# Attention and mixture-of-experts layer in fp32 parts: a second input buffer, earlier statistics of x, and another order of the value and expert products

**Trace summary.** The page is one execution under the profiler, slowest core; times in us unless marked ns, Lnnn a source line. Parts: engine busy times, 40 slices in busy tenths (PEclk is TensorE's granted clock), DMA queues, the critical chain, the costliest instruction groups (busy, mean ns, idle before and its releaser), DMA issues.

```text
span 1273.5 us, 29626 instructions
## 1 busy us (share of the span) xinstructions
PE 1188.7 (93%) x10176; PEld 1102.2 (87%) x10176; DVE 1057.6 (83%) x3593; ACT 747.8 (59%) x1733; POOL 540.2 (42%) x477
## 2 busy tenths in 40 slices
PE   3699999999999999999999999999999999999996
PEld 2589988898988889988889988889988889988886
DVE  3688888898888888888888888888888888888875
ACT  3566555666655666655666655666655666655652
POOL 3244444444444444444444444344444344444332
PEclk9699999999999999999999999999999999999999
DMA  5000000000000000000000000000000000000000
GB/s 147 12 13 21 21 21 9 13 21 21 21 20 10 12 21 21 21 21 11 12 21 20 21 21 18 5 21 21 21 21 21 2 21 21 21 21 21 2 10 17
DMA packets 28228, 25.86 MB, mean 20 GB/s; under 512 B 6640, under 2 KB 27536, under 8 KB 28080
## 3 DMA queue, kind: packets, MB, share of 16 engines
q1 hardware_dynamic: 27744, 23.83, 5.9%
q0 software_dynamic: 336, 0.14, 0.2%
HBM read 15.57 MB, written 8.39 MB: 19 GB/s over the span
## 4 chain that ended last, share of the span: by engine, by line
PE 46%; issue 25%; DVE 11%; POOL 9%; ACT 8%; DMA 1%; ACTq 0%; POOLq 0%; DVEq 0%
POOL hid_lo L1177 6%; PE up_ps L261 4%; PE attn_ps L261 4%; PE attn_ps L371 4%; PE up_ps L263 4%; PE down_ps L261 4%; PE up_ps L262 4%; PE attn_ps L262 4%; PE attn_ps L263 3%; ACT probs L617 3%; PE down_ps L263 3%; PE down_ps L262 3%; ACT relu_sb L657 2%; POOL rstd L1134 2%; PE attn_ps L310 2%
## 5 line engine op out<-in xcount | busy, mean ns | idle before, releaser
L1177 POOL TENSOR_TENSOR hid_lo<-relu,hid_hi 128x512 fp32r<-128x512 f32 x192 | 247.6, 1289 | 321.3 <-DVE hid_hi L984 321.3
L261 PE MATMUL down_ps<-down_hi,hid_hi 128*128 128x256 f32 x768 | 230.2, 300 | 44.2 <-DVE acc L999 38.7
L261 PE MATMUL up_ps<-x_hi,up_hi 128*128 128x256 f32 x768 | 225.3, 293 | 1.4 <-ACT x_hi L646 1.2
L999 DVE SCALAR_TENSOR_TENSOR acc<-down_ps,route_w,acc 128x256 f32<-128x256 f32 x512 | 217.3, 474 | 3.7 <-PE down_ps L263 2.8
L263 PE MATMUL down_ps<-down_hi,hid_lo 128*128 128x256 f32 x768 | 217.4, 283 | 0.0
L262 PE MATMUL down_ps<-down_lo,hid_hi 128*128 128x256 f32 x768 | 216.7, 282 | 0.0
L262 PE MATMUL up_ps<-x_lo,up_hi 128*128 128x256 f32 x768 | 214.2, 279 | 0.0
L263 PE MATMUL up_ps<-x_hi,up_lo 128*128 128x256 f32 x768 | 214.1, 279 | 0.0
L617 ACT ACTIVATE probs<-masked,neg_max,q_scale 128x333 f32<-128x333 f32 x256 | 168.9, 661 | 63.9 <-DVE neg_max L839 63.9
L261 PEld LDWEIGHTS down_ps<-down_hi,hid_hi 128*128 128x128 f32 x768 | 146.0, 190 | 56.4 <-issue 56.4
L657 ACT ACTIVATE relu_sb<-up_ps 128x512 f32<-128x512 f32 x192 | 113.1, 589 | 110.9 <-PE up_ps L263 110.8
(11 more groups left out here) (147 smaller groups left out, 2867.1 us busy)
## 6 DMA issues: line engine op xcount, KB each, us to landing
x_in<-in_x SPq DMA_DIRECT2D x32, 256.0 KB, 2.7
out<-acc SPq DMA_DIRECT2D x32, 256.0 KB, 2.2
c_in<-in_ctx SPq DMA_DIRECT2D x32, 77.0 KB
up_stage<-in_up_t SPq DMA_DIRECT2D x1, 1536.0 KB, 12.7
down_stage<-in_down_t SPq DMA_DIRECT2D x1, 1536.0 KB, 15.8
mask_in<-in_mask SPq DMA_DIRECT2D x32, 9.6 KB, 2.8
w_stage<-in_w_kv SPq DMA_DIRECT2D x1, 512.0 KB, 5.7
w_stage<-in_w_q SPq DMA_DIRECT2D x1, 256.0 KB, 5.1
```

The costliest lines, as they stand in the source:

```text
L261: nc.tensor.matmul(out_ap, s_hi, m_hi, start=first, stop=False)
L999: nc.vector.scalar_tensor_tensor(acc[:, t, :], down_ps[:, (e + 1) % 2, t * D:(t + 1) * D], route_w[:, t, e:e + 1], acc[:, t, :], ALU.mult, ...
L1177: nc.gpsimd.tensor_tensor(hid_lo[:, p % HID_RING, :], relu2[:, p % 2, :], hid_hi[:, p % HID_RING, :], ALU.subtract).then_inc(hid_lo_done, 1)
```

**Timings so far.**

| | before |
|---|---|
| time, median of 3 runs | 1275.27 us (1273.66 to 1275.74) |
| profiled execution: time, span | 1275.34 us, 1273.5 us |
| mean granted TensorE clock | 0.989 of full speed |
| TensorE matmul busy | 1188.7 us (93%) |
| VectorE busy | 1057.6 us (83%) |
| ScalarE busy | 747.8 us (59%) |
| GpSimd busy | 540.2 us (42%) |
| chain that ended last, by engine | PE 46%; issue 25%; DVE 11%; POOL 9%; ACT 8% |

**Computes.**

```python
x = x + xattn(ctx, layernorm(x), mask)   # keys and values: context rows and the normed x rows (333), 4 heads of 64
x = x + ffn(layernorm(x))                # 8 experts (128 wide, top 2) and a shared one (512 wide), relu squared

# xattn(x=ctx, latents=layernorm(x), mask)
xn, ln = layernorm(x) * g_x + b_x, layernorm(latents) * g_l + b_l
q, kv = ln @ W_q, concat([xn @ W_kv, ln @ W_kv])
q, k = rmsnorm(q) * gamma_q / 8, rmsnorm(k) * gamma_k
out = softmax(where(mask, q @ k.T, -max)) @ v @ W_out + b_out

# ffn
routed = sum over e of w[e] * relu(x @ up[e].T) ** 2 @ down[e].T   # w: sigmoid router, group of experts, top 2
shared = relu(x @ shared_up.T) ** 2 @ shared_down.T
```

**Modification.** x and the context rows get a second buffer (in the staging memory of the projection weights, free once their parts are made), and an item is loaded two steps ahead. VectorE takes the statistics of item b+1 ahead of the masks of item b's scores, the conversion of the context mask becomes a function of its own behind the second maximum, and x is normalized ahead of expert 0's addition and not between those of experts 0 and 1. GpSimd takes the reciprocal root after the first hidden low part instead of after the fourth. On TensorE all four value products run in one visit after `spread_inverse`, with expert 5's product behind them; pair 5's up product runs ahead of expert 2's product, and the transposes of the next item ahead of expert 3's. VectorE scales the attention output ahead of expert 5's addition.

```diff
@@ -83,8 +83,10 @@
...
-        x_in = sb("x_in", [P, T, D])
-        c_in = sb("c_in", [C, D])
+        x_first = sb("x_first", [P, T, D])
+        c_first = sb("c_first", [C, D])
+        x_in = (x_first[:], w_stage[:, 0, 0:T * D].rearrange("p (t d) -> p t d", d=D))
+        c_in = (c_first[:], w_stage[0:C, 1, 0:D])
         mask_in = sb("mask_in", [P, C], U8)
         mask_row = sb("mask_row", [P, KEYS])
...
@@ -162,7 +164,8 @@
...
         hid_lo = sb("hid_lo", [P, HID_RING, 2 * S], F32R)
         acc = sb("acc", [P, T, D])
-        carrier = sb("carrier", [P, 1 + FT * T])
+        CARRY1 = 1 + FT * T
+        carrier = sb("carrier", [P, CARRY1 + 1])
...
@@ -174,7 +177,9 @@
...
         weights_in, up_in, down_in = sem("weights_in"), sem("up_in"), sem("down_in")
         vectors_in = sem("vectors_in")
-        x_loaded, c_loaded, mask_loaded = sem("x_loaded"), sem("c_loaded"), sem("mask_loaded")
+        x_loaded = (sem("x_loaded_even"), sem("x_loaded_odd"))
+        c_loaded = (sem("c_loaded_even"), sem("c_loaded_odd"))
+        mask_loaded = sem("mask_loaded")
         stored = sem("stored")
...
@@ -220,35 +225,44 @@
...
         @block.sync
         def _(sp):
-            def load(b, first):
-                if not first:
-                    sp.wait_ge(x_hat_done, b)
-                    sp.wait_ge(x_res_done, b)
+            def load(b):
+                if b == 1:
+                    sp.wait_ge(w_lo_done, 1)
+                elif b > 1:
+                    sp.wait_ge(x_hat_done, b - 1)
+                    sp.wait_ge(x_res_done, b - 1)
+                sp.dma_start(x_in[b % 2], x[b].rearrange("(t p) d -> p t d", p=P)).then_inc(x_loaded[b % 2], DMA)
+                sp.dma_start(c_in[b % 2], ctx_in[b]).then_inc(c_loaded[b % 2], DMA)
+
+            def load_mask(b):
+                if b > 0:
                     sp.wait_ge(mask_done, b)
-                sp.dma_start(x_in[:], x[b].rearrange("(t p) d -> p t d", p=P)).then_inc(x_loaded, DMA)
-                sp.dma_start(c_in[:], ctx_in[b]).then_inc(c_loaded, DMA)
                 sp.dma_start(mask_in[:], mask[b].partition_broadcast(P)).then_inc(mask_loaded, DMA)
...
                 sp.dma_start(out[b].rearrange("(t p) d -> p t d", p=P), acc[:]).then_inc(stored, DMA)
-            load(0, True)
+            load(0)
+            load_mask(0)
             sp.dma_start(w_stage[:, :, 0:D], w_q.rearrange("(k p) n -> p k n", p=P)).then_inc(weights_in, DMA)
             sp.dma_start(w_stage[:, :, D:3 * D], w_kv.rearrange("(k p) n -> p k n", p=P)).then_inc(weights_in, DMA)
...
             sp.dma_start(up_stage[:], up_t.rearrange("(k p) n -> p k n", p=P)).then_inc(up_in, DMA)
             sp.dma_start(down_stage[:], down_t.rearrange("(f p) n -> p f n", p=P)).then_inc(down_in, DMA)
-            load(1, False)
+            load(1)
+            load_mask(1)
             def step(b, experts, following):
-                if following and not (isinstance(b, int) and b == 0):
-                    load(b + 1, False)
-                if experts:
-                    store(b - 1)
+                if b > 1:
+                    store(b - 2)
+                if b + 2 < B:
+                    load(b + 2)
+                    load_mask(b + 2)
             steps(step)
+            store(B - 2)
             store(B - 1)
             sp.wait_ge(stored, B * DMA)
...
@@ -506,22 +520,22 @@
...
                 ffn("up", 4)
                 ffn("down", 1)
-                probs_times_v(b, 0)
-                probs_times_v(b, 1)
                 transpose_probs(b, 4)
                 transpose_probs(b, 5)
                 transpose_probs(b, 6)
+                ffn("up", 5)
                 ffn("down", 2)
-                ffn("up", 5)
+                if following:
+                    transpose_ln(b + 1, experts)
                 ffn("down", 3)
-                if following:
-                    transpose_ln(b + 1, experts)
                 transpose_probs(b, 7)
                 ffn("down", 4)
-                ffn("down", 5)
                 spread_inverse(b, following)
+                probs_times_v(b, 0)
+                probs_times_v(b, 1)
                 probs_times_v(b, 2)
                 probs_times_v(b, 3)
+                ffn("down", 5)
                 if following:
                     project_kv(b + 1, 1)
...
@@ -737,17 +751,13 @@
...
                 k = b * LN1_STEPS
-                dve.wait_ge(x_loaded, b * DMA + DMA)
+                dve.wait_ge(x_loaded[b % 2], (b // 2 + 1) * DMA)
                 for t in range(T):
-                    nc.vector.bn_stats(stats1[:, t, :], x_in[:, t, :]).then_inc(ln1_step, 1)
-                dve.wait_ge(c_loaded, b * DMA + DMA)
-                nc.vector.bn_stats(stats1[0:C, T, :], c_in[:]).then_inc(ln1_step, 1)
-
-                dve.wait_ge(mask_loaded, b * DMA + DMA)
-                if not first:
-                    dve.wait_ge(mask_done, b)
+                    nc.vector.bn_stats(stats1[:, t, :], x_in[b % 2][:, t, :]).then_inc(ln1_step, 1)
+                dve.wait_ge(c_loaded[b % 2], (b // 2 + 1) * DMA)
+                nc.vector.bn_stats(stats1[0:C, T, :], c_in[b % 2]).then_inc(ln1_step, 1)
                 dve.wait_ge(ln1_step, k + T + 1)
-                nc.vector.tensor_scalar(mask_row[:, S:KEYS], mask_in[:], -1.0, MASKED, ALU.add, ALU.mult).then_inc(mask_done, 1)
+                carry(CARRY1)
                 if first:
                     dve.wait_ge(zeroed, 1)
...
@@ -759,14 +769,18 @@
...
                 nc.vector.tensor_scalar(var1[0:C, T:T + 1], mv1[0:C, T, 1:2], LN_EPS, None, ALU.add).then_inc(var1_done, 1)
+            def mask_keys(b):
+                dve.wait_ge(mask_loaded, b * DMA + DMA)
+                nc.vector.tensor_scalar(mask_row[:, S:KEYS], mask_in[:], -1.0, MASKED, ALU.add, ALU.mult).then_inc(mask_done, 1)
+
             def normalize1(b, first):
                 dve.wait_ge(rstd1_done, b + 1)
...
                     dve.wait_ge(lnt_ps, b * FT)
                 for t in range(T):
-                    nc.vector.tensor_scalar(x_hat[:, t, :], x_in[:, t, :], mv1[:, t, 0:1], rstd1[:, t:t + 1],
+                    nc.vector.tensor_scalar(x_hat[:, t, :], x_in[b % 2][:, t, :], mv1[:, t, 0:1], rstd1[:, t:t + 1],
                                             ALU.subtract, ALU.mult)
-                nc.vector.tensor_scalar(c_hat[:], c_in[:], mv1[0:C, T, 0:1], rstd1[0:C, T:T + 1],
+                nc.vector.tensor_scalar(c_hat[:], c_in[b % 2], mv1[0:C, T, 0:1], rstd1[0:C, T:T + 1],
                                         ALU.subtract, ALU.mult).then_inc(x_hat_done, 1)
...
@@ -1029,6 +1043,8 @@
...
                     dve.wait_ge(w_hi_done, 3)
                     split_lo(down_lo[:], down_stage[:], down_hi[:])
+                if following:
+                    layer_norm1(b + 1, False)
                 mask_scores(b, 0, first)
                 mask_scores(b, 1, first)
...
@@ -1042,12 +1058,14 @@
...
                 mask_scores(b, 7, first)
                 negate_max(b, 1)
+                if following:
+                    mask_keys(b + 1)
                 routing(9, 10, 11, 12)
                 if experts:
...
                 routing(13, 14, 15, 16)
                 if following:
-                    layer_norm1(b + 1, False)
+                    normalize1(b + 1, False)
                 routing(17)
                 high(3)
...
@@ -1055,8 +1073,6 @@
...
                 widen_inverse(b, 0, first)
                 high(4)
-                if following:
-                    normalize1(b + 1, False)
                 add(1)
                 invert_sums(b, 1)
...
@@ -1066,8 +1082,8 @@
...
                 high(5)
                 add(4)
+                attn_out(b, first)
                 add(5)
-                attn_out(b, first)
                 attn_low(b, 0)
                 attn_low(b, 1)
...
@@ -1095,6 +1111,7 @@
...
             last.then_inc(head_sel_done, 1)
             layer_norm1(0, True)
+            mask_keys(0)
             dve.wait_ge(vectors_in, 10 * DMA)
             nc.vector.tensor_tensor(gam_qk[:], gam_q[:], gam_k[:], ALU.mult).then_inc(gamma_done, 1)
...
@@ -1147,10 +1164,10 @@
...
             def residual(b, first):
-                pool.wait_ge(x_loaded, b * DMA + DMA)
+                pool.wait_ge(x_loaded[b % 2], (b // 2 + 1) * DMA)
                 if not first:
                     pool.wait_ge(x1_done, b * T)
-                nc.gpsimd.tensor_tensor(x_res[:], x_in[:], bout_row[:].unsqueeze(1).to_broadcast([P, T, D]),
+                nc.gpsimd.tensor_tensor(x_res[:], x_in[b % 2], bout_row[:].unsqueeze(1).to_broadcast([P, T, D]),
                                         ALU.add).then_inc(x_res_done, 1)
...
@@ -1186,11 +1203,11 @@
...
                 q_scales(b, first)
                 residual(b, first)
-                for p in range(4):
+                low(0)
+                if following:
+                    rstd_first(b + 1, False)
+                for p in range(1, 5):
```

(17 more changed lines are left out.)

**Forecast.** TensorE, busy for 93% of the span, was taken to bound the kernel. Per step, -1.28 - 0.1 + 0.45 + 0.4 + 0.3 gave about -0.2 us, times 31 is 7 us, so 1268 us, range 1250 to 1284.

**Effect.** Run time went down by 2.3%.

The changed kernel takes 1245.62 us, the median of 4 runs (1244.63 to 1246.21), against 1275.51 us for the kernel before on the same chip (4 runs, 1273.66 to 1276.69): a ratio of 0.9766, 95% interval 0.9753 to 0.978, 29.9 us less. The profiled execution spans 1242.1 us. The forecast was 1268 us, with a range of 1250 to 1284.

What follows compares the result with a forecast made beforehand.

Steps and rivals of the forecast that it cites:

- TensorE's order: On TensorE, one visit for the value products saves perhaps another 0.1 us of switching per step.
- The wait that goes: TensorE's 1.28 us wait per step ahead of expert 3's product, behind VectorE's root wait and normalization, vanishes.
- The price of the early statistics: Statistics ahead of VectorE's first mask delay masks about 1.1 us: 0.45 us at shared product, 0.4 at fourth transpose of probabilities.
- The 0.3 us at pair 5: At pair 5's low edge TensorE loses 0.3 us to expert 2's low part or the relu freeing the transposes' bank.
- The strongest way to the other side: Softmax delay plus statistics reach TensorE, 0.4 us more per step than saved: 1288 us; slower by over 0.2%: chance 0.28.

**Why the prediction was wrong.**

The direction was right and the size was not: 1268 us was forecast, a gain of 7 us, and 1245.62 us came, a gain of 29.9 us, below the range of 1250 to 1284.

**Main cause.** VectorE's normalization of the next item no longer stands between TensorE and the bank it needs. Before, TensorE stalled once per step ahead of expert 3's product, 38.7 us of shown waits in 30 steps; after, this wait is gone. With TensorE's calls in their old order, and only the buffer and the orders of VectorE and GpSimd changed, the kernel took 1255.63 us against 1274.41, 18.8 us less. How much of that the place of the normalization, the earlier root and GpSimd's order each bring was not run apart. TensorE's order brings the other 10 to 11 us, but only on that ground: alone it took 1327.16 us, 52.8 us more than the kernel before. About half of these 52.8 us is the wait for the late normalization; the other half is TensorE's clock, which fell from 2.4 to 1.2 GHz behind that wait in 19 of 28 steps, and these steps took 1.34 us more than the others.

**The wait that goes.** The prediction had the wait ahead of expert 3's product vanish. It named it rightly and sized it too small, with the 1.28 us of the idle row. Pair 5's up product and the wait took 2.86 us before and 1.39 us with only the wait gone, and expert 3's product 0.07 us less: 1.54 us per step. The row leaves out 0.26 us, mostly because idle time is counted from a modelled end, 0.28 us after a product's start, where the next could start after 0.12. The Trainium skill ("Perfetto Trace Analysis", Tensor Engine Instruction) states that the reported end of a matmul is an estimate; this trace agrees: products shown 0.28 us long start 0.12 us apart.

**The price of the early statistics.** Right in place and near in size. I expected the masks about 1.1 us later, 0.45 us at the shared product and 0.4 us at the fourth transpose of probabilities. Measured in one step were 1.01 us, 0.50 us and 0.49 us; averaged over 28 steps the two stalls are 0.46 and 0.47 us. With no statistics ahead of the masks both stalls went at once and the kernel took 1219.17 us, a step of 36.18 us against 37.08. The change thus gives back 0.90 us per step of what it gains.

**The 0.3 us at pair 5.** The prediction added 0.3 us for a wait for expert 2's low part, or for the relu that frees the bank of the next item's transposes. This step failed: the stall doesn't exist. Pair 5's relu ended at 606.90 and the transposes that need its bank started at 607.08; pair 3's low part ended at 605.41 and expert 2's product started at 606.07. I had summed ScalarE's work from the delayed maxima on, and carried an edge of a few tenths of a us on either side as if it were a cost.

**TensorE's order.** This step failed too: I gave it 0.1 us per step for switching, and it is worth 0.3 us or more. With the first two value products put back behind expert 1's product alone, a step took 37.41 us and not 37.08 (1255.51 us in all), with no wait in it: 0.09 us on the product ahead of the visit, 0.15 us in the visit over what its products take, and 0.08 us on the transposes behind it. The place of expert 5's product behind the value products matters almost as much: put back ahead of them alone, it waited for the addition that frees its bank, a step took 37.34 us and the kernel 1254.73 us. The two don't add up: with both undone, and the up product and the transposes too, it took 1255.63 us. There the products of experts 4 and 5 take 1.52 us together, with no wait; that the value products in front give VectorE the time it needs is my reading.

**The sum.** Per step I had -1.28 - 0.1 + 0.45 + 0.4 + 0.3, or -0.23 us. With the measured terms it is -1.54 - 0.35 + 0.50 + 0.49, or -0.90 us; the step fell by 0.98. The 0.35 is the difference between the steps with TensorE's old and new order, 37.43 and 37.08. With the two stalls averaged over 28 steps the sum is -0.96.

**The strongest way to the other side,** a delayed softmax chain that costs more than the wait it pays for, 1288 us, did not come: the delay of the masks was 1.01 us, and TensorE paid 0.90 us, less than the 1.54 us saved.

**What to carry to other kernels.**

When an engine waits for another once per step, look at what the other one did in front of the work that was waited for, and move that to where the first engine has slack; then look at what was delayed by it, here 0.90 us per step at two places further on. Before a block of the bound engine is moved, check what each block behind it needs at its new time: the same order was worth 10 to 11 us with its inputs early and cost 52.8 us with them late, about half of it by the lower clock behind the longer wait. Size a stall of TensorE from one block's start to the next one's, against the same block unstalled, and not by the idle row.

**What the runs showed of the hardware.**

- A wait of TensorE can cost more than its row, and a short one can have none: 1.54 us against 1.28, and 0.17 us (0.29 between two starts and not 0.12) without any row.
- TensorE's clock can fall behind a wait. With TensorE's new order alone it waited 1.90 us once per step, and in 19 of 28 steps the granted clock then fell from 1.00 (2.4 GHz) to 0.50 (1.2 GHz); expert 4's product took 1.43 us and not 0.79, and such a step 1.34 us more. In the kernel before, with its wait of 1.28 us per step, no step between 60 and 1200 us of the span shows a fall. No run changed the wait alone.
- Some of VectorE's instructions last until a GpSimd tensor operation beside them has ended. Normalization over two blocks took 1.71 us beside GpSimd's low part of pair 4 and 0.74 us when GpSimd was idle; the variance over two columns took 0.67 us and not 0.17, and ended 0.03 us after GpSimd's operation. Others beside the same operation take their usual time: an expert's addition 0.47 us, a mask 0.50 us, the statistics of a block 0.40 us. The Trainium skill ("GPSIMD Engine Reference", Specifications) says that GpSimd shares its SBUF interfaces with VectorE, with contention for some of VectorE's instructions; these rows agree. Shortening work that stands ahead of such an instruction gave 0.30 us per step and not the 1 us taken out.
- A second visit to products that fill 64 columns cost TensorE 0.32 us with no wait in sight: 24 of them take 1.46 us, and 48 in a row 2.77, and the blocks ahead of and behind the visit take 0.09 and 0.08 us more. What takes the time, no run here shows.
